# The edge test moved from GpSimd to VectorE, the extra columns gathered a step later, and setup laid into the first graph's preparation

**Profile.** One profiled execution on the slowest core, in us unless ns is written; L12 is line 12 of the kernel. 1 busy time (PEld: TensorE's weight loads), 2 busy tenths in 40 slices (PEclk: granted clock), 3 DMA queues, 4 the chain that ended last, 5 costly groups with the idle time before them and its releaser, 6 DMA issues.

```text
span 3829.9 us, 87330 instructions
## 1 busy us (share of the span) xinstructions
PE 3241.6 (85%) x26504; PEld 2970.4 (78%) x26505; DVE 2903.9 (76%) x6547; ACT 3115.1 (81%) x8326; POOL 2147.4 (56%) x2628
## 2 busy tenths in 40 slices
PE   3688888888879888888888988888988888888887
PEld 2588787878768787877877878787878778878877
DVE  3578777777778777877877877777877777878787
ACT  2688888878879788987888978888987888878887
POOL 2556664556645566554666555666555666555652
PEclk9899999999989999999999999999999999999999
DMA  1333232232322323323223223323222323223321
GB/s 36 107 99 104 94 112 75 91 98 92 110 79 84 98 93 109 102 80 96 98 89 108 96 82 98 106 87 115 84 89 91 112 88 115 79 85 98 99 89 44
DMA packets 284244, 355.69 MB, mean 93 GB/s; under 512 B 28208, under 2 KB 242736, under 8 KB 283696
## 3 DMA queue, kind: packets, MB, share of 16 engines
q1 hardware_dynamic: 250928, 231.55, 20.6%
q0 software_dynamic: 32768, 117.47, 8.1%
HBM read 223.09 MB, written 125.83 MB: 91 GB/s over the span
## 4 chain that ended last, share of the span: by engine, by line
PE 47%; POOL 19%; DVE 12%; issue 10%; ACT 9%; DVEq 1%; DMA 0%; ACTq 0%; SPq 0%; POOLq 0%; PEldq 0%
PE agg_even_ps L1297 8%; POOL table L508 7%; PE z_even_ps L1338 7%; PE z_odd_ps L1338 7%; POOL edge L473 6%; PE agg_odd_ps L1297 6%; PE p_ps L1153 4%; DVE pick L1063 3%; DVE spread L1092 2%; POOL rank_extra L524 2%; DVE msg L1038 2%; PE z_even_ps L1334 2%; PE z_odd_ps L1334 2%; ACT root L651 2%; ACT tmp L706 2%
## 5 line engine op out<-in xcount | busy, mean ns | idle before, releaser
L706 ACT ACTIVATE tmp<-nbr,r_sb 128x128 f32<-128x128 f32 x4224 | 1318.5, 389 | 25.0
L1063 DVE SCALAR_TENSOR_TENSOR pick<-rank,root_p 128x512 f32<-128x512 bf16 (+3 forms) x1536 | 846.8, 581 | 102.0 <-PE z_odd_ps L1338 53.6
L508 POOL DMA_INDIRECT table<-stage,row_id x512 | 740.9, 1447 | 170.5 <-issue 149.6
L1092 DVE SCALAR_TENSOR_TENSOR spread<-nbr 128x512 f32<-128x512 bf16 (+3 forms) x1536 | 823.3, 563 | 6.7 <-PE agg_even_ps L1297 5.5
L523 POOL COPY root_extra<-root_p 128x32 f32<-128x32 f32 (+4 forms) x768 | 360.5, 469 | 622.7 <-ACT root_p L665 622.7
L691 ACT ACTIVATE msg<-msg 128x768 f32<-128x768 f32 x768 | 647.1, 843 | 39.9 <-issue 20.0
L1297 PE MATMUL agg_odd_ps<-spread,msg 128*128 128x128 f32 x4608 | 583.8, 277 | 26.7 <-issue 19.1
L1338 PEld LDWEIGHTS z_even_ps<-mi_g,pick 128*128 128x128 f32 x4608 | 572.2, 193 | 27.6 <-issue 3.3
L1338 PEld LDWEIGHTS z_odd_ps<-mi_g,pick 128*128 128x128 f32 x4608 | 571.1, 193 | 26.0 <-issue 0.7
L1038 DVE TENSOR_TENSOR msg<-z_odd_ps,tmp 128x768 f32<-128x768 f32 x384 | 364.2, 949 | 296.0 <-ACT tmp L706 294.1
L1338 PE MATMUL z_odd_ps<-mi_g,pick 128*128 128x129 f32 x4608 | 582.4, 276 | 0.0
(11 more groups left out here) (213 smaller groups left out, 4671.0 us busy)
## 6 DMA issues: line engine op xcount, KB each, us to landing
nbr<-table SPq DMA_DIRECT2D x128, 640.0 KB, 4.8
adj_g<-in_adj SPq DMA_DIRECT2D x32, 1024.0 KB, 6.7
nbr_root<-table SPq DMA_DIRECT2D x128, 256.0 KB, 5.8
nbr_extra<-table SPq DMA_DIRECT2D x384, 70.0 KB
nbr_extra<-table SPq DMA_DIRECT2D x128, 90.0 KB
nbr_extra<-table SPq DMA_DIRECT2D x256, 40.0 KB
x_g<-in_x SPq DMA_DIRECT2D x32, 256.0 KB, 3.1
table<-stage,row_id POOLq DMA_INDIRECT x512
```

The source lines that it names most:

```text
L508: pool.indirect_dma_start(table[q], bass.IndirectOffsetOnAxis(ap=row_id[:, jt * TB + it:jt * TB + it + 1], axis=0), stage[:, jt, it, :], N ...
L706: last = act.activation(tmp[:, c % 2, n - FROM[u], :], half_row, ACT.Identity, scale=r_sb[:, c % 2, n - FROM[u]:n - FROM[u] + 1])
L1063: ins = dve.scalar_tensor_tensor(into.rearrange("p k n -> p (k n)"), rank[:, it % 2, span], float(MARK + t), root_p[:, it % 2, span], ALU. ...
L1092: ins = dve.scalar_tensor_tensor(into, ranks(nbr[:, it, jt:jt + count, A_RANK:A_ROOT]), float(MARK + t), nbr[:, it, jt:jt + count, A_ADJ:A ...
```

**Starting point.**

- time, median of 3 runs: 3824.88 us (3823.39 to 3827.58)
- profiled execution, its time: 3831.64 us
- profiled execution, its span: 3829.9 us
- mean granted clock of TensorE: 0.956
- busy: TensorE matmul: 3241.6 us (85%)
- busy: ScalarE: 3115.1 us (81%)
- busy: VectorE: 2903.9 us (76%)
- busy: GpSimd: 2147.4 us (56%)
- GpSimd, edge tests (line 473), 128 of 128x512: 253.4 us, 1995 ns each
- VectorE, 128x512 picks and the like (line 1063), mean over four shapes: 581 ns each

**Reference program.**

```
# layer 0
adj1 = adj + eye;  dis = adj1.sum(2) ** -0.5
h = layernorm(x + (dis * adj1 * dis) @ (x @ w0) + b0)
# layer 1, for each pair of nodes (i, j)
pre = h[j] @ W1[:D] + h[i] @ W1[D:] + b1
msg = gelu(layernorm(pre) * g1 + be1)
agg[i] = sum over j of adj[i, j] * msg[i, j]
u = layernorm(concat(h, agg) @ W2 + b2) * g2 + be2
out = layernorm(h + u)
```

**Modification.** The edge test of a graph leaves GpSimd. VectorE makes it in the same stage, 2, two of the four blocks in each of two slots of the step. `T_EXTRA` goes from 5 to 6, which puts the gather of a block's extra columns one step later, into the step in which that block's messages begin. VectorE's setup is cut into three functions, called ahead of stages 3, 8 and 12 of the first graph; `be_split` is split once and copied. The engines' waits on the setup move to the first use of what it makes.

```diff
@@ -85,7 +85,7 @@
 NORM = 400
 
 SORT_FROM = 3
-T_RANK, T_ROOT, T_EXTRA = 3, 4, 5
+T_RANK, T_ROOT, T_EXTRA = 3, 4, 6
 R_RANK, R_ROOT, NR = 0, 1, 2
 
 A_ADJ, A_MJ, A_RANK, A_ROOT, ROW = 0, P, 2 * P, 2 * P + P // 2, 3 * P + P // 2
@@ -465,13 +465,6 @@
                     wait_alone(pool, p_own, a * 2 + 1)
                     wait_alone(pool, p_xb, a + 1)
                     pool.tensor_tensor(pre_g[:, :, :], pre_g[:, :, :], own, ALU.add).then_inc(p_own, 1)
-                if s == S_EDGE:
-
-                    wait_alone(pool, p_load, (a + 1) * 32)
-                    wait_alone(pool, p_deg, a + 1)
-                    for it in range(TB):
-                        last = pool.tensor_scalar(edge[:, it, :], adj_g[:, it, :], 0.0, 0.0, ALU.is_equal, ALU.is_equal)
-                    last.then_inc(p_edge, 1)
                 if s == S_MJ:
 
                     wait_alone(pool, p_ev, a * NF + (F_MJ + 1))
@@ -567,7 +560,7 @@
 
         @block.scalar
         def _(act):
-            act.wait_ge(s_setup, 1)
+            act.wait_ge(s_ident, N_IDENT)
 
             def prepare(a, q, s):
                 p = p_ps[:, 0, :]
@@ -768,49 +761,56 @@
                 for k in (1, 2):
                     step(dve.scalar_tensor_tensor(into, parts[0:3, k, :], ident[0:3, k:k + 1], into, ALU.mult, ALU.add))
 
-            dve.wait_ge(s_const, 16 * N_CONST)
             dve.wait_ge(s_ident, N_IDENT)
...
             step(dve.memset(x_v[:, :], 1.0))
 
...
+            def setup_weights():
+                dve.wait_ge(s_const, 16 * N_CONST)
+                for k in range(2):
+                    step(dve.reduce_sum(mean1[:, k:k + 1], w1_sb[:, k, :], AX.X))
+                step(dve.reduce_sum(mean1[:, 2:3], b1_all, AX.X))
+                step(dve.tensor_scalar(mean1[:, :], mean1[:, :], -1.0 / D, None, ALU.mult))
...
+                step(dve.scalar_tensor_tensor(lower[:, :], ident[:, :], float(MARK), lower[:, :], ALU.mult, ALU.add))
+                dve.sem_inc(s_setup, 1)
+
+            def setup_limits():
+                for k, cap in enumerate(FIRST_CAPS):
+                    dve.memset(first_slot[:, k:k + 1], float(MARK + cap + 1))
+                step(dve.tensor_copy(ident_b[:, :], ident[:, :]))
+                for k, limit in enumerate(LIMITS):
+                    last = dve.memset(limits[:, k:k + 1], float(limit))
...
+                step(dve.tensor_copy(o_slot[:, :], first_slot[:, :]))
+                step(dve.tensor_copy(o_slotT[:, :], first_slotT[:, :]))
+
+            def setup_splits():
+                for rows in (mi_split[:, :], b2_split[:, :], be_split[:, :, :]):
+                    step(dve.memset(rows, 0.0))
+                split(mi_split[0:3, :], b1_all)
+                split(b2_split[0:3, :], b2_all)
+                split(be_split[0:3, 0, 0:D], be1_all)
+                step(dve.tensor_copy(be_split[0:3, 1:3, :], be_split[0:3, 0:1, :].to_broadcast([3, 2, D + 1])))
+                dve.sem_inc(s_setup, 1)
+
 
             def last_run(a, e, n, s, slot):
 
@@ -869,6 +869,14 @@
                     dve.wait_ge(y_seq, (a + 1) * POWS)
                     dve.scalar_tensor_tensor(shift1[:, :], mv1[:, :, 0], -1.0, y_y[:, :], ALU.mult, ALU.mult).then_inc(p_shift, 1)
 
+                if s == S_EDGE and slot in (1, 3):
+                    if slot == 1:
+                        dve.wait_ge(p_load, (a + 1) * 32)
+                        dve.wait_ge(p_deg, a + 1)
+                    for it in (slot - 1, slot):
+                        last = dve.tensor_scalar(edge[:, it, :], adj_g[:, it, :], 0.0, None, ALU.not_equal)
+                    if slot == 3:
+                        last.then_inc(p_edge, 1)
                 if (s, slot) == (S_CLS, 0):
                     dve.wait_ge(p_fill, a * NF + (F_CNT + 1))
                     dve.tensor_copy(counted[:, :], p[:, 0:TB * TB])
@@ -1105,6 +1113,12 @@
 
             def alone():
                 for s in range(GC):
+                    if s == S_X:
+                        setup_weights()
+                    if s == S_PRE:
+                        setup_limits()
+                    if s == S_HT:
+                        setup_splits()
                     for slot in range(RUNS):
                         last_run(0, None, 0, s, slot)
                         prepare(0, 0, s, slot)
@@ -1118,7 +1132,6 @@
         @block.tensor
         def _(pe):
             pe.wait_ge(s_ident, N_IDENT)
-            pe.wait_ge(s_setup, 1)
             mm, transpose = nc.tensor.matmul, nc.tensor.transpose
 
             def prepare(a, q, s):
@@ -1141,6 +1154,8 @@
                         last.then_inc(p_fill, 1)
                 if s == S_SUP:
                     free(F_SUP)
+                    if is_int(a, 1):
+                        pe.wait_ge(s_const, 16 * N_CONST)
                     for it in range(TB):
                         last = mm(p[:, it * D:(it + 1) * D], xT[:, it * P:(it + 1) * P], w0_sb[:, :], start=True, stop=True)
                     last.then_inc(p_fill, 1)
@@ -1156,6 +1171,8 @@
                 for jt in range(TB):
                     if s == S_RANK[jt]:
                         if jt == 0:
+                            if is_int(a, 1):
+                                pe.wait_ge(s_setup, 1)
                             pe.wait_ge(p_edge, a + 1)
                             if not is_int(a, 1):
                                 pe.wait_ge(t_ev, a * (TB * NR) - (TB - 1) * NR)
@@ -1205,6 +1222,8 @@
                     mm(p, w1_sb[:, 0, :], hT[:, q, :], start=True, stop=True).then_inc(p_fill, 1)
                 if s in (S_MI, S_MJ):
                     free(F_MI if s == S_MI else F_MJ)
+                    if is_int(a, 1) and s == S_MJ:
+                        pe.wait_ge(s_setup, 2)
                     for it in range(TB):
                         dst = p[:, it * D:(it + 1) * D]
                         last = mm(dst, hT[:, q, it * P:(it + 1) * P], w1g_sb[:, 1 if s == S_MI else 0, :], start=True, stop=(s == S_MJ))
```

More of the change, by code:

```diff
@@ L769, in split @@
                     step(dve.scalar_tensor_tensor(into, parts[0:3, k, :], ident[0:3, k:k + 1], into, ALU.mult, ALU.add))
-            dve.wait_ge(s_const, 16 * N_CONST)
             dve.wait_ge(s_ident, N_IDENT)
[L773 to L794, removed]
-            step(dve.memset(x_v[:, :], 1.0))
@@ L797, in _ @@
[L797 to L810, removed]
@@ L811, in _ @@
-            step(dve.tensor_copy(o_slot[:, :], first_slot[:, :]))
-            step(dve.tensor_copy(o_slotT[:, :], first_slotT[:, :]))
-            dve.sem_inc(s_setup, 1)
+            step(dve.memset(x_v[:, :], 1.0))
+            def setup_weights():
[4 more added lines that the diff above has]
+                step(dve.tensor_scalar(mean1[:, :], mean1[:, :], -1.0 / D, None, ALU.mult))
+                for k in range(2):
+                    step(dve.tensor_scalar(w1_sb[:, k, :], w1_sb[:, k, :], mean1[:, k:k + 1], None, ALU.add))
+                    step(dve.tensor_tensor(w1g_sb[:, k, :], w1_sb[:, k, :], g1_all, ALU.mult))
+                step(dve.tensor_scalar(b1_all, b1_all, mean1[:, 2:3], None, ALU.add))
+                step(dve.tensor_scalar(b1_col[:, :], b1_col[:, :], mean1[:, 2:3], None, ALU.add))
+                for k in range(2):
+                    step(dve.scalar_tensor_tensor(w1_sb[:, k, 0:D - 1], w1_sb[:, k, D - 1:D].to_broadcast([P, D - 1]), TURN, w1_sb[:, k, 0:D - 1],
+                                                  ALU.mult, ALU.add))
+                    step(dve.memset(w1_sb[:, k, D - 1:D], 0.0))
+                step(dve.scalar_tensor_tensor(b1_col[:, :], b1_all[:, D - 1:D], TURN, b1_col[:, :], ALU.mult, ALU.add))
+                step(dve.scalar_tensor_tensor(b1_col[:, :], ident[:, D - 1:D], 0.0, b1_col[:, :], ALU.is_equal, ALU.mult))
+                step(dve.tensor_tensor(b1_all, b1_all, g1_all, ALU.mult))
+                step(dve.scalar_tensor_tensor(lower[:, :], ident[:, :], float(MARK), lower[:, :], ALU.mult, ALU.add))
+                dve.sem_inc(s_setup, 1)
@@ new lines, in setup_limits @@
+            def setup_limits():
[4 more added lines that the diff above has]
+                    last = dve.memset(limits[:, k:k + 1], float(limit))
+                step(last)
+                step(dve.tensor_tensor(spot_caps[:, :, :], spots[:, :].unsqueeze(2).to_broadcast([P, TB, len(LIMITS)]),
+                                       limits[:, :].unsqueeze(1).to_broadcast([P, TB, len(LIMITS)]), ALU.is_lt))
+                step(dve.tensor_reduce(first_slotT[:, :], spot_caps[:, :, :], AX.X, ALU.add))
+                step(dve.tensor_scalar(first_slotT[:, :], first_slotT[:, :], float(MARK + CAPS[-1] + 1), None, ALU.add))
+                for m in range(EXTRA_TILES):
+                    step(dve.tensor_tensor(rest[:, :], slots[:, m * P:(m + 1) * P], ident[:, :], ALU.mult))
+                    step(dve.reduce_sum(slots_p[:, m:m + 1], rest[:, :], AX.X))
+                step(dve.tensor_copy(o_slot[:, :], first_slot[:, :]))
```

(1 more changed line is left out.)

**Effect.** Change in run time: -5.8%.

The kernel after takes 3605.65 us (median of 4, 3598.26 to 3615.54) against 3826.23 us for the kernel before (median of 4, beside it): a ratio of 0.9425, 95% interval 0.94 to 0.9449. That is 220.6 us less. TensorE's mean granted clock went from 0.956 to 0.973.

A forecast was written before the change was run, and what follows sets the result against it. It took the stretch around the edge test to be bound by GpSimd's order of work. About 5 us per graph over 30 graphs, plus 25 us at the start, gave 3825 - 150 - 25 = 3650 us, range 3580 to 3735.

The forecast's parts named there:

- The cause: Around the edge test: GpSimd does four tests, 7.96 us, before the degree's power -0.5, 1.67 us, for which other engines wait.
- TensorE's wait for the scaled support closes: Middle of the run: with `dis` about 6 us earlier, TensorE's 6.48 us wait for `sup` almost closes.
- VectorE gives back 2.3 us per graph: VectorE, close to full there, delays later messages by its added tests: 6.48 - 2.3 = 4.2 us net.
- The slow first half of the adjacency product gives back 1 us: After TensorE's wait: first half takes 3.49 us, second 1.79 us; some 1 us of these 1.7 comes back.
- The sum per graph: Steady graphs: about 5 us less per graph, 150 us over 30 graphs.
- The later gather does nothing: GpSimd's order: between the gather's old and new place stands only the edge test, which is gone; no change.
- The setup, 20 us, and 5 us for the test in the first graph: Start: TensorE's first transpose could begin near 17 us, not 39.5; about 20 us saved, 5 more from GpSimd's test leaving.

**Why the prediction was right in direction and range, and where its sum was off.**

It foretold 3650 us (3580 to 3735) and a faster kernel; measured were 3605.65 us.

**The cause: right.** It said that GpSimd made the edge tests, 7.96 us per graph, ahead of the power -0.5 of the degree, for which VectorE, ScalarE and TensorE then waited in turn. This is the main cause of the 220.6 us: moving the test to VectorE and nothing else took the kernel from 3830.85 to 3626.71 us, 204 us less. With the test left on GpSimd at the same cost and only put behind the power, the kernel took 3594.61 us against 3830.85 us beside it, a ratio of 0.938. So neither VectorE's speed nor a relieved GpSimd was needed; a late place in one engine's order was. In the trace of the kernel before, VectorE began to form the power's operand at 1733.81 us, and the power began at 1749.22 us, with 7.96 us of tests right in front of it:

```profile
1733.81 0.34 DVE L830 SCALAR_TENSOR_TENSOR x_v<-degree 128x4 f32<-128x4 f32 x1
```

The Trainium skill, "PSUM — Partial Sum Buffer", section "Engine vs sequencer instructions", calls the queues of ScalarE, VectorE and GpSimd strict FIFO; the trace agrees, with those 15.4 us, in which GpSimd worked off what stood in front of the power.

**TensorE's wait for the scaled support closes: right.** It was 6.1 us a time (140.3 us in 23 waits between 500 and 3400 us); no such wait is left there after.

**VectorE gives back 2.3 us per graph: wrong.** This is the step that failed. It subtracted the tests' whole length from the gain, 6.48 - 2.3 = 4.2 us. Two things were missed. First, the tests were shorter than estimated, 0.42 us each (median) in place of 0.5 to 0.65. The Trainium skill, "VectorE: DVE Perf Modes", section "Mode 2×_2P — use both read ports for one tensor", gives a one-source operation on fp32 in SBUF two results per cycle, and a two-tensor operation not; the trace agrees in that this test took 0.42 us where the pick of two tensors of the same size, the operation it was priced from, took 0.69. Second, VectorE's time there was not TensorE's time. In the step that holds them VectorE had waited 1.88 us for ScalarE, and the four tests, 1.49 us, went into that wait (0.29 us left). Nor did they delay the inverse root of the degree, which was foretold to come only 6 us earlier for them: VectorE still waited 2.08 us for the power there. What TensorE stood for afterwards in this stretch was the read of the sorted table, 2.15 us a time (1.4 before). With each test made twice the kernel took 3611.93 us, 6 us more and within the noise, while TensorE's wait for the table fell from 53.8 to 4.4 us and its wait for VectorE's messages rose from 118.8 to 181.6 us. Waits that run beside each other aren't added.

**The slow first half of the adjacency product gives back 1 us: right in kind, too small.** It took 3.49 us before and 2.00 us after, 1.5 us less. One matmul of the product took 421 ns in the median between 150 and 700 us before and 275 ns after; the means over the whole run are 345 and 281 ns. Two stretches of the kernel before, the first right behind the wait, show the granted clock; it stands behind the busy times of TensorE's matmuls and weight loads, VectorE, ScalarE and GpSimd:

```profile
1752.40:1756.00 3.60, 3.59 (x19) 3.59 (x20) 3.60 (x5) 3.57 (x12) 2.64 (x2) 0.57 0.00 0
1756.00:1759.30 3.30, 3.30 (x32) 3.22 (x30) 3.10 (x8) 3.27 (x10) 1.27 (x2) 1.00 0.00 0
```

It was 0.57, mostly the lower of TensorE's two levels (1.2 GHz), and then 1.00, the upper one (2.4 GHz). Over 500 to 3400 us it went from 0.96 before to 0.98 after. Part of this is lost again behind the wait for the table: behind 3.15 us of it twelve matmuls took 2.79 us where others take 1.5, with a granted clock of 0.75 from 1739.3 to 1751.0 us.

**The sum per graph.** Foretold were 5 us, measured 6.2 (114.5 us per graph before, 108.4 after): over 31 graphs 191 us, in place of 150 foretold for 30.

**The later gather does nothing: right.** With it back in its old step the kernel took 3606.03 us, against 3605.65 us. Between the two places only the test had stood.

**The setup, 20 us, and 5 us for the test in the first graph: right as a sum.** The setup alone took the kernel from 3830.85 to 3813.1 us, 10 to 23 us less by its interval; put on top of the test on VectorE, it took it from 3626.71 to 3606.03 us, 20.7 us less. The first graph's inverse root of the degree came at 53.7 us before, at 30.7 with the new setup alone, at 48.4 with the test on VectorE alone, and at 30.4 with both: in the first graph the 5.3 us of the test are not added to the setup's, since VectorE's moved setup, from 23.05 to 28.0 us, then stands ahead of the degree.

**Open.** The test on GpSimd behind the power beats the test on VectorE by 32 us (3594.61 and 3626.71 us, both with the old setup and on the same chip), so VectorE was the worse of these two places. TensorE's wait for the table is 1.41 us a time there (35.2 us in 25 waits) against 2.18 us (52.3 in 24), and TensorE's own work is 9.7 us shorter (3184.6 against 3194.3 us busy): together 27 us. With the test once on VectorE, about every third of these reads is late. The read in front of the 3.15 us wait was issued at 1733.07 us, and from 2.0 to 2.75 us after that the DMA queues moved, in packets, MB and share:

```profile
q1 hardware_dynamic: 184, 0.24, 93.2%
q8 instruction: 1, 0.02, 13.3%
```

Over 26 graphs of each of the seven traces, one such read a graph, every read with a transfer of queue q8, of the kind that the page calls instruction, beginning in that stretch took 5.45 to 6.71 us to land (29 reads), and the reads with none from 0.5 us ahead of their issue to 5 us after it took 4.04 to 5.39 us (97 reads). The 29 are 26 of 78 with the test once on VectorE, 3 of 78 with it on GpSimd, and none of 26 with it twice on VectorE. So the place of the test also shifts this transfer against the read. That the transfer causes the late read was not tested by a run.

**What to carry to other kernels.**

Before moving work to a faster engine, look at what stands behind it in its own engine's order: when a short operation on the critical chain is queued behind a long one that is needed only later, swapping the two gets the gain, here by changing one stage number and with a better time than the move. Price work that is added to another engine by the waits that it falls into and by what its consumer waits for at that point, not by its length. When a wait is removed, look for the next one at the same place.

**What the runs showed of the hardware.**

The same test of 128x512 values took 1909 ns on GpSimd (median, two comparisons) and 420 ns on VectorE (one comparison), a factor of 4.5; the engine and the number of comparisons changed together. And a wait of TensorE costs more than its length: the 16 matmuls right behind the 6.48 us took 3.49 us, the next 16 of the same form 1.95 us (1.79 us on the chain that ended last).
